# Self parts of a graph layer summed by TensorE instead of VectorE, and degree sums cut into five pieces

## The chip, the cores and the metric

The kernel runs on one core of a Trainium2 chip. The metric is the device time of the core in microseconds. Five engines work side by side, each on its own queue in order: TensorE (PE; its weight loads are listed as PEld), VectorE (DVE), ScalarE (ACT), GpSimd (POOL) and SyncE (SP), which only issues transfers. Semaphores order them against each other.

## The reference

Four graph layers follow each other on 625 nodes with 512 features and 10000 edges, each with a residual sum and a layer norm. Only the first block is changed. It sums, for every node, the messages of its edges and a self part, whose weights depend on the type of the node (three relations, three node types):

```python
xr = jnp.einsum('nd,rde->rne', x, W_rel)
msg = xr[edge_type, edge_src] + b_rel[edge_type]
agg = jax.ops.segment_sum(msg, edge_dst, num_segments=N_NODES)
xs = jnp.einsum('nd,tde->tne', x, W_self)
h_self = xs[node_type, jnp.arange(N_NODES)] + b_self[node_type]
return jax.nn.relu(h_self + agg)
...
x = _layernorm(x + _L0_gnn_ref(...), axis=-1)
```

The second block averages over neighbours, so it needs each node's number of edges (its degree).

## The kernel before

Nodes lie in five row blocks of 125. Edges are sorted on the chip into 83 tiles of up to 128 edges whose targets lie in one row block. The messages `xr` were written to memory earlier, and POOL gathers the 128 rows of a tile by indirect transfers, up to 38 tiles ahead.

The stage in question is a loop over these 83 tiles (`for i, t in enumerate(ORDER)` on PE, `for t in range(TE)` on ACT and DVE). For each tile ACT copies the gathered rows to a rounded high part (`m_high`, L1190), DVE makes the low part (`m_low`, L1704), and PE multiplies both by the tile's 0/1 matrix into the open sum of its row block, banks 0 to 4 of PSUM (L909, two matmuls, "a pair" below). High and low parts have `MR` = 4 buffers, so ACT can start on tile t only when PE has done tile t-4. Every fourth tile DVE makes four 0/1 matrices (L1664).

Other work is put between the tiles by hand-written positions:

- **Fills.** Ten products of 12 matmuls, x by `W_self` of types 1 and 2, go into banks 7, 5 and 6 (L806). Each is cut into four pieces of three matmuls, which follow the tiles at `FILL_AT[i]` - 3 to `FILL_AT[i]`. Type 0 was done ahead of the loop and put by ACT, masked by node type, into the rows `H` ("work", L1181).
- **Self sums.** `self_sum(i)` on DVE (L1551), five tiles after a fill, adds the fill times the mask of its type to `H`.
- **Weights.** `W4_AT` to `W7_AT` place the splitting of the next four matrices: four ACT copies (L1106) and four DVE subtractions (L1467) each. The first fill piece waits for all four of `W4_AT`; ACT's first copy of `W7_AT`, at its tile 72, waits for the last fill.
- **Degrees.** After tile 4 (`DEG_AT`) PE makes ten matmuls in plain float32 (L852) that sum the edge counts. Later DVE clips them (L1733, L1734), ACT copies them (L1206), PE transposes them (L859), DVE takes the rest (L1737, L1679 to L1681).

After the last tile PE adds `b_self` by ten matmuls (L923) and hands over the banks one by one. DVE adds `H` (L1806), then relu and the residual (L1809), then statistics; ACT normalizes (L1120), and PE transposes (L698) for the next block's first products (L706).

Of the kernel before, what the change touches and what calls it, by code (L numbers as in the profile page):

```python
# [7 lines left out]
ALU = mybir.AluOpType  # L8
ACT = mybir.ActivationFunctionType
# [11 lines left out]
NT = -(-N // P)  # L21
# [5 lines left out]
R = N // NT  # L27
# [4 lines left out]
TE = (E + NT * (P - 1)) // P  # L32
# [11 lines left out]
MR = 4  # L44
# [5 lines left out]
NREL = 3  # L50
# [3 lines left out]
DP = 34  # L54
# [7 lines left out]
HI, LO = 0, 1  # L62
# [20 lines left out]
for q in range(TL // 2):  # L83
    a, b = LEAD + 3 * q, TF + 2 * q
# [9 lines left out]
DEG_AT = 4  # L94
W4_AT, W5_AT, W6_AT, W7_AT = 10, 24, 50, 72
FIRST_FILL, FILL_STEP = 20, 3
FILL_AT = [-1] * NT + [21 + j * 48 // 9 for j in range((NREL - 1) * NT)]
FBANK = (7, 5, 6)


class Chain:
# [4 lines left out]
    def link(self, ins):  # L106
        self.n += 1
        ins.then_inc(self.sem, 1)
        self.eng.wait_ge(self.sem, self.n)


def build(nc, x, src, dst, etype, ew, ntype, weights, b_rel, b_self, b1_l1, ln_g, ln_b,
# [8 lines left out]
    with ExitStack() as ctx:  # L121
# [3 lines left out]
        def sem(name):  # L125
            return ctx.enter_context(nc.semaphore(name))
# [8 lines left out]
        B = sb("block_in", [P, NT, D])  # L135
# [3 lines left out]
        H = at(h_at, 0, "work", [P, NT, D])  # L139
# [77 lines left out]
        TC = at(a_at, APAD * 4, "counts", [P, NT, N])  # L217
# [31 lines left out]
        BSELF = at(g_at, 14336, "b_self_parts", [NREL, 2, D], F32R)  # L249
# [3 lines left out]
        TYP = at(r_at, 0, "type_onehot", [NREL, N], F32R)  # L253
# [23 lines left out]
        ident = sb("ident", [P, P])  # L277
# [9 lines left out]
        onef = sb("onef", [P, P])  # L287
# [60 lines left out]
        c_out2 = sem("counts_out_by_dve")  # L348
# [11 lines left out]
        ln_ready = sem("ln_ready")  # L360
        self_done = sem("self_done")
        self_out = sem("self_out")
        y_done = sem("y_done")
        y_hi = sem("y_hi")
        y_out = sem("y_out")
# [329 lines left out]
        def _(pe):  # L695
# [149 lines left out]
                mm = close(b)  # L845
            mm.then_inc(c_done, 1)

            def deg_rows():
                pe.wait_ge(c_out2, 3)
                for h in range(2):  # L850
                    for s in range(NT):
                        mm = pe.matmul(ps[0:DP, 5 + h, 0:313 - h], onef[0:R, 0:DP], TC[0:R, s, 313 * h:313 + 312 * h],  # L852
                                       start=s == 0, stop=s == NT - 1)
                mm.then_inc(deg_done, 1)

            def deg_columns():
                pe.wait_ge(dg_made, 1)
                for n in range(NT):
                    mm = pe.transpose(ps[0:R, 6, 4 * n:4 * n + 4], DG[0:4, n * R:(n + 1) * R], ident[0:4, 0:4])  # L859
                mm.then_inc(deg_tr, 1)  # L860
# [35 lines left out]
            for i, t in enumerate(ORDER):  # L896
                if t < TF:
                    if t % PK == 0:
                        wd = word(1, t // PK)
                    d = field(wd, 6 * (t % PK), 7, NT - 1)  # L900
                else:
                    if t == TF or t % PK == 0:
                        rest = rest_word(t // PK)
                    d = field(rest, 6 * (t % PK), 7, NT - 1)
                if i % SK == 0:
                    pe.wait_ge(s0_made, i // SK + 1)
                pe.wait_ge(m_made, i + 1)
                for a in (HI, LO):
                    mm = pe.matmul(ps[0:R, d, :], S[:, i // SK % SR, i % SK, :], M[:, i % MR, a, :],  # L909
                                   start=False, stop=False, skip_group_check=True)  # L910
                mm.then_inc(m_free, 1)
                if i == DEG_AT:
                    deg_rows()
                if i == DEG_AT + 5:
                    deg_columns()
                while done < NREL * NT * KT and FILL_AT[done // KT] - (KT - 1 - done % KT) * 5 // KT <= i:
                    fill(done)
                    done += 1
            assert done == NREL * NT * KT
            pe.wait_ge(small_in, 64)  # L920
            for n in range(NT):
                for a in (HI, LO):
                    mm = pe.matmul(ps[0:R, n, :], TYP[:, n * R:(n + 1) * R], BSELF[:, a, :],  # L923
                                   start=False, stop=a == LO)
                mm.then_inc(agg_done, 1)
            def x_tile(l, n):
                pe.wait_ge(xd_made, NT * l + n + 1)
                transposes(n, H[0:R, n, :])
# [170 lines left out]
        def _(act):  # L1099
# [74 lines left out]
            act.wait_ge(y_done, NREL * NT)  # L1174
            w_highs(3)

            def self_first(n):
                act.wait_ge(self_done, n + 1)
                if n == 0:
                    act.wait_ge(rec_out, 32)  # L1180
                nc.scalar.activation(H[0:R, n, :], ps[0:R, 7, :], ACT.Copy, scale=maskc[0:R, n, 0:1])\  # L1181
                    .then_inc(self_out, 1)

            def m_high(t):
                act.wait_ge(gath[arrival(t)], landed(t))
# [4 lines left out]
                nc.scalar.copy(M[:, t % MR, HI, :], G[place(t)][:, :]).then_inc(m_hi, 1)  # L1190

            for n in range(3):
                self_first(n)
            for t in range(AHEAD):
                m_high(t)
            for n in range(3, NT):
                self_first(n)
            act.wait_ge(c_done, 1)
            for k in range(4):
                nc.scalar.copy(TCB[:, 4 * k:4 * k + PIECES[k], :], counted(k)).then_inc(c_out, 1)  # L1200
            for t in range(TE):
                if t >= AHEAD:
                    m_high(t)
                if t == DEG_AT + 7:
                    act.wait_ge(dg_made, 1)
                    nc.scalar.copy(DGR[:, :], DG[:, :]).then_inc(dgr_made, 1)  # L1206
                if t == W4_AT:
                    act.wait_ge(m_made, GA)
                if t in range(W4_AT, W4_AT + 8, 2):
                    w_high(4, (t - W4_AT) // 2)  # L1210
                if t == W5_AT:
                    act.wait_ge(self_done, NT)
                if t in range(W5_AT, W5_AT + 8, 2):
                    w_high(5, (t - W5_AT) // 2)
                if t == W6_AT:
                    act.wait_ge(self_done, 2 * NT)
# [209 lines left out]
        def _(v):  # L1426
# [120 lines left out]
            def self_sum(i):  # L1547
                t, n = divmod(i, NT)
                v.wait_ge(self_done, i + 1)
                v.wait_ge(self_out, i)  # L1550
                v.scalar_tensor_tensor(out=H[0:R, n, :], in0=ps[0:R, FBANK[i % 3], :], scalar=maskc[0:R, n, t:t + 1],  # L1551
                                       in1=H[0:R, n, :], op0=ALU.mult, op1=ALU.add).then_inc(self_out, 1)
# [160 lines left out]
            for t in range(TE):  # L1713
                if t % SK == 0 and t:
                    g = t // SK
                    if g >= SR:
                        v.wait_ge(m_free, SK * (g - SR + 1))
                    onehots(g)
                if t in range(W4_AT + 4, W4_AT + 12, 2):
                    w_low(4, (t - W4_AT - 4) // 2)  # L1720
                if t >= AHEAD:
                    m_low(t)
                if t - MR - 1 in FILL_AT[NT:]:
                    self_sum(FILL_AT.index(t - MR - 1))
# [6 lines left out]
                if t == DEG_AT + 5:  # L1731
# [3 lines left out]
                if t == DEG_AT + 9:  # L1735
# [3 lines left out]
                if t == DEG_AT + 11:  # L1739
                    degrees()  # L1740
            for i in range(NREL * NT):
                if FILL_AT[i] + MR + 1 >= TE:
                    self_sum(i)

            def stats(rows, n):
                link(v.bn_stats(st[0:R, n, 0, :], rows))
# [56 lines left out]

            def agg_add(n):
                v.wait_ge(agg_done, n + 1)
                link(v.tensor_tensor(H[0:R, n, :], ps[0:R, n, :], H[0:R, n, :], ALU.add))  # L1806

            def agg_stats(n):
                link(v.scalar_tensor_tensor(out=H[0:R, n, :], in0=H[0:R, n, :], scalar=0.0, in1=B[0:R, n, :],  # L1809
                                            op0=ALU.max, op1=ALU.add))  # L1810
                stats(H[0:R, n, :], n)

            v.wait_ge(self_out, 3 * NT)
            normed_rows(0, 0, agg_add, agg_stats)

            def set_lhs(c):
# [257 lines left out]
```

## Time and profile before

| what | value |
|---|---|
| median of 3 runs | 906.75 us (903.98 to 906.91) |
| the profiled execution, its own time | 902.56 us |
| its span in the trace | 900.7 us |
| busy: PE, DVE, ACT, POOL | 805.2, 705.4, 541.8, 276.1 us |
| mean granted TensorE clock | 0.955 of full speed |
| the loop over 83 tiles | about 155.7 to 246.0 us of the span |

The span runs from the first to the last instruction. Busy times say how long an engine worked, not whether anyone waited for it; that is read from the chain of work that ended last, from the idle time ahead of an instruction, and from sums over a stretch.

### The profile page before, as it was taken

What the parts mean: (1) busy time and instruction counts of PE and PEld (TensorE: products, weight loads), DVE (VectorE), ACT (ScalarE), POOL (GpSimd) and SP (SyncE); (2) the same over time, 40 slices, a digit from 0 to 9 for tenths busy, and PEclk for the clock granted to TensorE, in tenths of its full rate; (3) what the DMA queues carried; (4) which work ended last, traced back from release to release, by engine and by line L of the source; (5) the groups of instructions that cost most, each with busy time, mean ns of one, the idle gap of its engine ahead of it and who ended that gap; (6) DMA issues with size and microseconds to landing.
All of it is one profiled execution on the core that took longest, in us unless ns stands there. A gap on an engine that the chain in (4) does not pass through costs nothing.

```text
span 900.7 us, 13364 instructions
## 1 busy us (share of the span) xinstructions
PE 805.2 (89%) x3565; PEld 602.1 (67%) x3565; DVE 705.4 (78%) x1261; ACT 541.8 (60%) x1024; POOL 276.1 (31%) x230
## 2 busy tenths in 40 slices
PE   2979888899879999978998989989999989999895
PEld 1667455477557768755667857777667867769674
DVE  7998844799876968896788768987779777897635
ACT  3278212566654422555787668876778767875646
POOL 3000377677000000036560067500764008620000
PEclk9889899899979899997999999999999999999998
DMA  5323267587262340418883199931997239951101
GB/s 118 105 81 93 90 186 196 170 275 225 89 242 84 125 127 1 145 50 175 193 208 99 54 217 208 210 104 51 223 205 191 86 102 201 223 125 47 47 3 55
DMA packets 61335, 122.22 MB, mean 136 GB/s; under 512 B 9096, under 2 KB 22698, under 8 KB 61269
## 3 DMA queue, kind: packets, MB, share of 16 engines
q0 software_dynamic: 22096, 52.18, 26.7%
q1 hardware_dynamic: 39173, 69.17, 24.7%
q8 instruction: 39, 0.64, 0.3%
q14 instruction: 27, 0.22, 0.1%
HBM read 105.60 MB, written 15.73 MB: 135 GB/s over the span
## 4 chain that ended last, share of the span: by engine, by line
PE 67%; DVE 17%; ACT 10%; issue 3%; DMA 2%; ACTq 0%; SPq 0%; DVEq 0%
PE ps L1050 14%; PE ps L706 12%; PE ps L1027 10%; PE ps L1089 6%; PE ps L1074 6%; PE ps L806 4%; PE ps L963 4%; PE ps L909 3%; DVE z_parts L1956 2%; DVE gathered_parts L1704 2%; PE ps L840 2%; PE ps L698 2%; ACT slot_recs L1151 2%; ACT queued L1303 2%; DVE w L1467 1%
## 5 line engine op out<-in xcount | busy, mean ns | idle before, releaser
L678 POOL DMA_INDIRECT queued<-node_rows,srci x92 | 144.9, 1575 | 211.7 <-DMA node_rows<-work 154.6
L1050 PE MATMUL ps<-z_parts,onehot_dst 128*125 128x512 f32 x664 | 192.6, 401 | 4.9 <-DVE z_parts L1956 2.9
L1956 DVE SCALAR_TENSOR_TENSOR z_parts<-ps,z_parts 128x512 fp32r<-128x512 f32 x216 | 146.7, 689 | 39.6 <-ACT z_parts L1359 34.6
L706 PE MATMUL ps<-w,xT 128*125 128x512 f32 x660 | 172.3, 414 | 5.1 <-DVE w L1467 5.1
L1359 ACT ACTIVATE z_parts<-ps 128x512 fp32r<-128x512 f32 x216 | 127.8, 597 | 56.4 <-PE ps L1027 51.3
L706 PEld LDWEIGHTS ps<-w,xT 128*125 128x125 f32 x660 | 127.6, 197 | 37.3 <-issue 6.8
L1050 PEld LDWEIGHTS ps<-z_parts,onehot_dst 128*125 128x125 f32 x664 | 118.2, 186 | 48.9 <-issue 22.1
L1027 PE MATMUL ps<-x_parts,gather_lhs 128*128 x408 | 132.1, 405 | 6.0 <-DVE z_parts L1956 5.8
L1027 PEld LDWEIGHTS ps<-x_parts,gather_lhs 128*128 128x128 f32 x408 | 75.6, 189 | 31.8 <-issue 15.5
L1956 DVE SCALAR_TENSOR_TENSOR z_parts<-queued,z_parts 128x512 fp32r<-128x512 f32 x116 | 79.6, 686 | 9.6 <-ACT z_parts L1359 9.4
L672 POOL DMA_INDIRECT gathered<-rel_rows,rowi x75 | 75.6, 1008 | 29.0 <-issue 19.8
L1359 ACT ACTIVATE z_parts<-queued 128x512 fp32r<-128x512 f32 x116 | 73.2, 631 | 4.6 <-PE ps L1050 3.8
L1074 PE MATMUL ps<-x_parts,w 128*128 128x312 f32 (+1 forms) x384 | 61.3, 319 | 4.9 <-ACT x_parts L1102 4.9
L1303 ACT ACTIVATE queued<-we_rows,wt 128x512 f32<-128x512 f32 x92 | 62.1, 713 | 3.8 <-DMA we_rows<-in_we 3.8
L1074 PEld LDWEIGHTS ps<-x_parts,w 128*128 128x128 f32 x384 | 58.3, 198 | 6.7 <-issue 4.4
L1190 ACT CAST gathered_parts<-gathered 128x512 fp32r<-128x512 f32 x75 | 45.2, 619 | 28.9 <-PE ps L909 28.7
L687 POOL TENSOR_TENSOR work<-x_cur,be_rows 125x512 f32<-125x512 f32 x5 | 8.3, 1653 | 173.8 <-ACT x_cur L1120 173.8
L909 PE MATMUL ps<-gathered_parts,onehot_dst 128*125 128x512 f32 x166 | 53.6, 427 | 8.0 <-DVE gathered_parts L1704 7.5
L1106 ACT CAST w<-w_stage 128x512 fp32r<-128x512 f32 x88 | 49.6, 617 | 14.9 <-DMA w_stage<-in_weights 13.8
L1467 DVE TENSOR_TENSOR w<-w_stage,w 128x512 fp32r<-128x512 f32 x88 | 56.5, 686 | 1.6 <-ACT w L1106 1.5
L1089 PE MATMUL ps<-w,xT 128*125 128x512 f32 x240 | 57.0, 397 | 0.0
L806 PE MATMUL ps<-w,xT 128*125 128x512 f32 x180 | 55.4, 417 | 1.5 <-ACT work L1181 1.2
(285 smaller groups left out, 1134.0 us busy)
## 6 DMA issues: line engine op xcount, KB each, us to landing
w_stage<-in_weights SPq DMA_DIRECT2D x88, 256.0 KB, 3.8
onehot_dst<-onehot_rows SPq DMA_DIRECT2D x80, 250.0 KB, 5.0
onehot_rows<-onehot_dst SPq DMA_DIRECT2D x20, 250.0 KB, 2.2
gather_lhs<-edge_src_rows SPq DMA_DIRECT2D x8, 432.0 KB, 8.1
node_rows<-work SPq DMA_DIRECT2D x20, 160.0 KB, 2.0
queued<-node_rows,srci POOLq DMA_INDIRECT x116, 6.6
node_rows<-work SPq DMA_DIRECT2D x20, 90.0 KB, 2.0
rel_rows<-rel_rows_out SPq DMA_DIRECT2D x10, 160.0 KB, 2.0
```

The costliest lines, as they stand in the source:

```text
L672: gp.indirect_dma_start(G[place(i)][:, :], None, xr_d, bass.IndirectOffsetOnAxis(ap=rowi[:, t:t + 1], axis=0)).then_inc(gath[arrival(i)], 16)
L678: gp.indirect_dma_start(Q[k % QR][:, :], None, xb_d, row, compute_op=ALU.add)\
L706: mm = pe.matmul(ps[0:R, bank, :], lt[:, a, k, n * R:(n + 1) * R], w[:, b, k, :], start=first and k == 0 and (a, b) == THREE[0], stop=last ...
L806: mm = pe.matmul(ps[0:R, FBANK[i % 3] if t else 7, :], XT[:, a, k, n * R:(n + 1) * R], W[(NREL + t) % 2][:, b, k, :], start=k == 0 and (a, ...
L909: mm = pe.matmul(ps[0:R, d, :], S[:, i // SK % SR, i % SK, :], M[:, i % MR, a, :], start=False, stop=False, skip_group_check=True)
L1027: mm = pe.matmul(ps[:, 5 + t % 3, :], L[:, t, :], XS[:, a, bass.ds(s, 1), :], start=a == HI, stop=a == LO)
L1050: mm = pe.matmul(ps[0:R, d, :], S[:, j // SK % SR, j % SK, :], Z[:, g % ZR, a, :], start=False, stop=False, skip_group_check=True)
L1074: mm = pe.matmul(ps[:, HBANKS[i], 0:HC[h]], W[0][:, a, k, o * P:(o + 1) * P], GT[:, b, k, HC[0] * h:HC[0] * h + HC[h]], start=k == 0 and a ...
L1089: mm = pe.matmul(ps[0:R, n, :], XT[:, a, k, n * R:(n + 1) * R], W[1][:, b, k, :], start=False, stop=k == KT - 1 and (a, b) == THREE[-1])
L1303: nc.scalar.activation(Q[k % QR][:, :], WEB[:, :], ACT.Copy, scale=wt[:, TF + k:TF + k + 1])\
L1359: nc.scalar.activation(Z[:, g % ZR, HI, :], of, ACT.Relu).then_inc(z_hi, 1)
L1956: v.scalar_tensor_tensor(out=Z[:, g % ZR, LO, :], in0=of, scalar=0.0, in1=Z[:, g % ZR, HI, :].bitcast(F32), op0=ALU.max, op1=ALU.subtract) ...
```

## The change

Five things change, all in the stage above.

- Each of the 15 self parts now enters the open sum of its row block on PE: `self_add(i)` multiplies `H` of the block by the identity matrix, in plain float32, into bank 0 to 4. Five of them follow tiles 6, 8, 10, 12 and 14 (type 0), ten follow a fill by eight tiles.
- The masked copy of a fill to `H` is made by ACT for all types (`self_row`), where DVE added it before (`self_sum`). ACT's copy of a later type waits until PE has taken the earlier one out of `H`.
- The bias matmuls move from after the loop to tiles 15 to 19, and five small matmuls close the sums at the end.
- The degree sums are cut: two matmuls after each of tiles 4 to 8 instead of ten after tile 4. What follows them comes four tiles later.
- The addition of `H` after the loop is gone, and relu and residual read PSUM. The fill positions shift slightly (first from 21 to 22, last from 69 to 68).

```diff
-FILL_AT = [-1] * NT + [21 + j * 48 // 9 for j in range((NREL - 1) * NT)]
+FILL_AT = [-1] * NT + [22 + j * 46 // 9 for j in range((NREL - 1) * NT)]
+ADD_AT = [6 + 2 * n for n in range(NT)] + [t + 8 for t in FILL_AT[NT:]]
+BIAS_AT = 15
...
+            def deg_rows(s):
+                if s == 0:
+                    pe.wait_ge(c_out2, 3)
                 for h in range(2):
-                    for s in range(NT):
-                        mm = pe.matmul(ps[0:DP, 5 + h, 0:313 - h], onef[0:R, 0:DP], TC[0:R, s, 313 * h:313 + 312 * h],
-                                       start=s == 0, stop=s == NT - 1)
-                mm.then_inc(deg_done, 1)
+                    mm = pe.matmul(ps[0:DP, 5 + h, 0:313 - h], onef[0:R, 0:DP], TC[0:R, s, 313 * h:313 + 312 * h],
+                                   start=s == 0, stop=s == NT - 1)
+                if s == NT - 1:
+                    mm.then_inc(deg_done, 1)
+
+            def self_bias(n):
+                pe.wait_ge(small_in, 64)
+                for a in (HI, LO):
+                    pe.matmul(ps[0:R, n, :], TYP[:, n * R:(n + 1) * R], BSELF[:, a, :], start=False, stop=False,
+                              skip_group_check=True)
+
+            def self_add(i):
+                pe.wait_ge(self_out, i + 1)
+                pe.matmul(ps[0:R, i % NT, :], ident[0:R, 0:R], H[0:R, i % NT, :], start=False, stop=False,
+                          skip_group_check=True).then_inc(self_in, 1)
...
-                if i == DEG_AT:
-                    deg_rows()
-                if i == DEG_AT + 5:
+                if DEG_AT <= i < DEG_AT + NT:
+                    deg_rows(i - DEG_AT)
+                if i == DEG_AT + 9:
                     deg_columns()
+                if BIAS_AT <= i < BIAS_AT + NT:
+                    self_bias(i - BIAS_AT)
+                if i in ADD_AT:
+                    self_add(ADD_AT.index(i))
...
             for n in range(NT):
-                for a in (HI, LO):
-                    mm = pe.matmul(ps[0:R, n, :], TYP[:, n * R:(n + 1) * R], BSELF[:, a, :],
-                                   start=False, stop=a == LO)
-                mm.then_inc(agg_done, 1)
+                close(n, R).then_inc(agg_done, 1)
...
+            def self_row(i):
+                t, n = divmod(i, NT)
+                act.wait_ge(self_done, i + 1)
+                if i == 0:
                     act.wait_ge(rec_out, 32)
-                nc.scalar.activation(H[0:R, n, :], ps[0:R, 7, :], ACT.Copy, scale=maskc[0:R, n, 0:1])\
-                    .then_inc(self_out, 1)
+                if t:
+                    act.wait_ge(self_in, i - NT + 1)
+                nc.scalar.activation(H[0:R, n, :], ps[0:R, FBANK[i % 3] if t else 7, :], ACT.Copy,
+                                     scale=maskc[0:R, n, t:t + 1]).then_inc(self_out, 1)
...
+                if t - MR - 1 in FILL_AT[NT:]:
+                    self_row(FILL_AT.index(t - MR - 1))
...
-                if t - MR - 1 in FILL_AT[NT:]:
-                    self_sum(FILL_AT.index(t - MR - 1))
...
             def agg_add(n):
                 v.wait_ge(agg_done, n + 1)
-                link(v.tensor_tensor(H[0:R, n, :], ps[0:R, n, :], H[0:R, n, :], ALU.add))
+                link(v.scalar_tensor_tensor(out=H[0:R, n, :], in0=ps[0:R, n, :], scalar=0.0, in1=B[0:R, n, :],
+                                            op0=ALU.max, op1=ALU.add))
 
             def agg_stats(n):
-                link(v.scalar_tensor_tensor(out=H[0:R, n, :], in0=H[0:R, n, :], scalar=0.0, in1=B[0:R, n, :],
-                                            op0=ALU.max, op1=ALU.add))
                 stats(H[0:R, n, :], n)
```

The first place is PE's queue at tile 4. Before, the whole degree sum stands behind the pair of that tile ("counts" are the edge counts; "L909 ISA" is the register work that picks a tile's bank):

```order
L909 MATMUL ps<-gathered_parts,onehot_dst 125x512 x2
L852 MATMUL ps<-counts,onef 34x313 x5
L852 MATMUL ps<-counts,onef 34x312 x5
L720 TENSOR_LOAD packed
L909 REGISTER_ALU
```

In the change, from the second piece of the degree sum on (PE, tiles 5 and 6; pairs are on L924 now, "work" is `H`):

```order
L924 MATMUL ps<-gathered_parts,onehot_dst 125x512 x2
L855 MATMUL ps<-counts,onef 34x313
L855 MATMUL ps<-counts,onef 34x312
L924 REGISTER_ALU x2
L924 ISA
L924 MATMUL ps<-gathered_parts,onehot_dst 125x512 x2
L855 MATMUL ps<-counts,onef 34x313
L855 MATMUL ps<-counts,onef 34x312
L868 MATMUL ps<-work,ident 125x512
```

Two matmuls of the ten now follow each of five tiles, and behind tile 6 the first `self_add` (L868) joins the queue.

The second place is PE's queue among the fills. Before, pairs and fill pieces alternate:

```order
L806 MATMUL ps<-w,xT 125x512 x3
L909 REGISTER_ALU x2
L909 ISA
L909 MATMUL ps<-gathered_parts,onehot_dst 125x512 x2
L806 MATMUL ps<-w,xT 125x512 x3
```

In the change, PE at tiles 29 and 30:

```order
L809 MATMUL ps<-w,xT 125x512 x3
L924 REGISTER_ALU x2
L924 ISA
L924 MATMUL ps<-gathered_parts,onehot_dst 125x512 x2
L868 MATMUL ps<-work,ident 125x512
L809 MATMUL ps<-w,xT 125x512 x3
```

One `self_add` stands between a pair and a piece once in about five tiles.

The third place is ACT's queue where the last fill ends, at its tiles 72 to 74. Before, the copies of gathered rows alternate with the copies of a weight matrix (w):

```order
L1190 CAST gathered_parts<-gathered_134 128x512
L1106 CAST w<-w_stage 128x512
L1190 CAST gathered_parts<-gathered_135 128x512
L1190 CAST gathered_parts<-gathered_136 128x512
L1106 CAST w<-w_stage 128x512
```

In the change (ACT, the same tiles; gathered copies are on L1208, weights on L1121):

```order
L1208 CAST gathered_parts<-gathered_134 128x512
L1121 CAST w<-w_stage 128x512
L1208 CAST gathered_parts<-gathered_135 128x512
L1199 ACTIVATE work<-ps,type_columns 125x512
L1208 CAST gathered_parts<-gathered_136 128x512
```

The last masked copy (L1199) now stands ahead of the gathered copy of tile 74.

## Rows read from the trace of the kernel before

**Rows 1.** The page: the span, and each engine's busy time and share.

```profile
span 900.7 us, 13364 instructions
PE 805.2 (89%) x3565; PEld 602.1 (67%) x3565; DVE 705.4 (78%) x1261; ACT 541.8 (60%) x1024; POOL 276.1 (31%) x230
```

**Rows 2.** Busy time by stretch; columns stand in the first line.

```profile
core 0: us, PE busy (x) PEld busy (x) DVE busy (x) ACT busy (x) POOL busy (x), PEclk, DMA share, GB/s
165.00:175.00 10.00, 7.66 (x27) 3.94 (x27) 8.56 (x17) 8.18 (x15) 6.78 (x4) 0.98 0.29 86
175.00:185.00 10.00, 8.47 (x26) 5.98 (x27) 8.35 (x15) 4.86 (x8) 7.56 (x9) 0.68 0.90 296
195.00:205.00 10.00, 9.80 (x41) 6.94 (x40) 10.00 (x17) 5.69 (x11) 7.56 (x9) 1.00 0.89 297
235.00:245.00 10.00, 6.44 (x20) 2.72 (x19) 9.66 (x17) 8.34 (x15) 0.00 (x0) 1.00 0.14 50
```

**Rows 3.** Chain that ended last, from tile 4 on: start, duration, what.

```profile
158.84 0.72 PE ps L909 x2
159.56 5.38 PE ps L852 x20
...
178.23 0.64 DVE onehot_dst L1664
178.87 0.61 DVE w L1467
...
179.53 1.65 PE ps L806 x3
181.17 0.67 PE ps L909 x2
181.85 0.69 PE ps L806 x3
182.54 0.46 PE ps L909 x2
...
211.91 0.69 DVE gathered_parts L1704
...
222.53 0.61 DVE gathered_parts L1704
```

**Rows 4.** In order of time around the degree sums: idle time and its releaser in brackets.

```profile
161.04 0.74 DVE L1704 TENSOR_TENSOR gathered_parts<-gathered,gathered_parts 128x512 fp32r<-128x512 f32 x1
...
165.69 1.14 ACT L1190 CAST gathered_parts<-gathered 128x512 fp32r<-128x512 f32 x2 [5.14 <-PE ps L909]
166.34 0.69 DVE L1704 TENSOR_TENSOR gathered_parts<-gathered,gathered_parts 128x512 fp32r<-128x512 f32 x1 [4.57 <-ACT gathered_parts L1190]
...
166.95 0.47 DVE L1733 TENSOR_SCALAR deg_four<-ps 34x313 f32<-34x313 f32 x1
...
168.03 0.70 PE L859 MATMUL ps<-ident,deg_four 4*125 4x4 f32 x5
...
170.88 0.80 DVE L1737 TENSOR_TENSOR deg_rows<-deg_four,deg_rows 2x625 fp32r<-2x625 f32 x1
...
173.52 0.16 DVE L1679 COPY deg<-ps 125x5 f32<-125x5 f32 x1
173.72 0.19 DVE L1680 RECIPROCAL rdeg<-deg 125x5 f32<-125x5 f32 x1
```

**Rows 5.** Groups of 181.9 to 234.2: count, busy, mean ns, idle before.

```profile
L806 PE MATMUL ps<-w,xT 128*125 128x512 f32 x117 | 33.5, 394 | 0.0
L1704 DVE TENSOR_TENSOR gathered_parts<-gathered,gathered_parts 128x512 fp32r<-128x512 f32 x50 | 33.1, 690 | 2.9 <-ACT gathered_parts L1190 2.8
L909 PE MATMUL ps<-gathered_parts,onehot_dst 128*125 128x512 f32 x101 | 30.7, 400 | 0.8 <-DVE gathered_parts L1704 0.6 <-issue 0.2
L1551 DVE SCALAR_TENSOR_TENSOR work<-ps,type_columns,work 125x512 f32<-125x512 f32 x9 | 6.7, 742 | 0.0
```

**Rows 6.** In order of time where the fills end.

```profile
233.28 0.85 PE L806 MATMUL ps<-w,xT 128*125 128x512 f32 x3
234.17 0.62 ACT L1106 CAST w<-w_stage 128x512 fp32r<-128x512 f32 x1 [1.18 <-PE ps L806]
235.34 1.29 DVE L1704 TENSOR_TENSOR gathered_parts<-gathered,gathered_parts 128x512 fp32r<-128x512 f32 x2 [1.20 <-ACT gathered_parts L1190]
```

**Rows 7.** Chain that ended last, from the last tiles to the next block.

```profile
240.90 0.60 DVE w L1467
241.50 0.60 DVE gathered_parts L1704
...
244.70 1.32 PE ps L909 x4
246.03 0.66 PE ps L923 x2
...
246.78 0.70 DVE work L1806
247.50 0.70 DVE work L1809
...
256.09 4.62 PE ps L706 x12
```

**Rows 8.** ACT's masked copies of type 0, ahead of the loop: count, busy, mean ns.

```profile
L1181 ACT ACTIVATE work<-ps,type_columns 125x512 f32<-125x512 f32 x5 | 3.4, 687 | 40.5 <-PE ps L806 40.5
```

More of the change, by code:

```diff
@@ L362, in build @@
         self_out = sem("self_out")
+        self_in = sem("self_in")
         y_done = sem("y_done")
@@ L919, in _ @@
             assert done == NREL * NT * KT
-            pe.wait_ge(small_in, 64)
             for n in range(NT):
-                for a in (HI, LO):
-                    mm = pe.matmul(ps[0:R, n, :], TYP[:, n * R:(n + 1) * R], BSELF[:, a, :],
-                                   start=False, stop=a == LO)
-                mm.then_inc(agg_done, 1)
+                close(n, R).then_inc(agg_done, 1)
             def x_tile(l, n):
@@ L1175, in _ @@
             w_highs(3)
-            def self_first(n):
-                act.wait_ge(self_done, n + 1)
-                if n == 0:
+            def self_row(i):
+                t, n = divmod(i, NT)
+                act.wait_ge(self_done, i + 1)
+                if i == 0:
                     act.wait_ge(rec_out, 32)
-                nc.scalar.activation(H[0:R, n, :], ps[0:R, 7, :], ACT.Copy, scale=maskc[0:R, n, 0:1])\
-                    .then_inc(self_out, 1)
+                if t:
+                    act.wait_ge(self_in, i - NT + 1)
+                nc.scalar.activation(H[0:R, n, :], ps[0:R, FBANK[i % 3] if t else 7, :], ACT.Copy,
+                                     scale=maskc[0:R, n, t:t + 1]).then_inc(self_out, 1)
             def m_high(t):
@@ L1192, in _ @@
             for n in range(3):
-                self_first(n)
+                self_row(n)
             for t in range(AHEAD):
@@ L1196, in _ @@
             for n in range(3, NT):
-                self_first(n)
+                self_row(n)
             act.wait_ge(c_done, 1)
@@ L1203, in _ @@
                     m_high(t)
-                if t == DEG_AT + 7:
+                if t - MR - 1 in FILL_AT[NT:]:
+                    self_row(FILL_AT.index(t - MR - 1))
+                if t == DEG_AT + 11:
                     act.wait_ge(dg_made, 1)
@@ L1545, in slot_onehots @@
                 ins.then_inc(so_val, 1)
[L1547 to L1552, printed above, removed]
             v.wait_ge(wp_hi, 1)
@@ L1730, in _ @@
                     w_low(7, (t - W7_AT - 4) // 2)
-                if t == DEG_AT + 5:
+                if t == DEG_AT + 9:
                     v.wait_ge(deg_done, 1)
@@ L1734, in _ @@
                     v.tensor_scalar(DG[:, 313:N], ps[0:DP, 6, 0:312], 1.0, None, ALU.max).then_inc(dg_made, 1)
-                if t == DEG_AT + 9:
+                if t == DEG_AT + 13:
                     v.wait_ge(dgr_made, 1)
@@ L1738, in _ @@
                         .then_inc(dgr_made, 1)
-                if t == DEG_AT + 11:
+                if t == DEG_AT + 15:
                     degrees()
-            for i in range(NREL * NT):
-                if FILL_AT[i] + MR + 1 >= TE:
-                    self_sum(i)
             def stats(rows, n):
@@ L1805, in agg_add @@
                 v.wait_ge(agg_done, n + 1)
-                link(v.tensor_tensor(H[0:R, n, :], ps[0:R, n, :], H[0:R, n, :], ALU.add))
+                link(v.scalar_tensor_tensor(out=H[0:R, n, :], in0=ps[0:R, n, :], scalar=0.0, in1=B[0:R, n, :],
+                                            op0=ALU.max, op1=ALU.add))
             def agg_stats(n):
-                link(v.scalar_tensor_tensor(out=H[0:R, n, :], in0=H[0:R, n, :], scalar=0.0, in1=B[0:R, n, :],
-                                            op0=ALU.max, op1=ALU.add))
                 stats(H[0:R, n, :], n)
-            v.wait_ge(self_out, 3 * NT)
             normed_rows(0, 0, agg_add, agg_stats)
```

2 lines of the change are left out of this document (removed).

## Prediction

> **What bounds the kernel now.** I read the page first: PE is busy 89% of the span and DVE 78% [rows 1]. That is an average over many stages and says nothing of this one, so the table by stretch came next. In the loop the two engines change places. From 165 to 175 us DVE has 8.56 us of work in 10 and PE 7.66, with gaps; from 195 to 205 both are full (9.80 and 10.00); from 235 to 245 DVE has 9.66 and PE only 6.44 [rows 2]. The chain of work that ended last tells which of them the end hangs on: PE through the degree sums (159.56, 5.38 us for 20 records), then DVE up to 179.5 us, PE again, DVE from 211.9 to 223.1 [rows 3], and DVE after the last fill, to 244.7 us [rows 7]. In the second of these DVE stretches PE is nearly full too: from 181.9 to 234.2 us it was idle for 0.8 us in all [rows 5]. So a move of work from DVE to PE gains where DVE is on the chain and loses where PE is, and the question is which stretch is longer.
>
> **Prices.** These are distances in a busy queue, not the listed means, which hold the drain of a pipeline.
> - A pair of L909 takes 0.465 us (0.46 at 182.54) and a fill piece of three 0.695 (0.69 at 181.85) [rows 3]: 0.232 per record of 512 columns.
> - DVE takes 0.60 for a low part or a weight subtraction [rows 7], 0.60 to 0.64 for four 0/1 matrices [rows 3] and, by the same pipelining, about 0.66 for a self sum whose listed mean is 742 ns [rows 5].
> - A masked copy on ACT is listed at 687 ns [rows 8], some 0.60 in a row.
> - The trace has no `self_add`. Its nearest relative is the degree matmul: plain float32, ten calls listed as 20 records, 5.38 us [rows 3], thus 0.54 per call of 313 columns, 1.72 ns per column. At 512 columns that is 0.88 us. Below, it could cost one record of the kind of L909 (0.23) or two (0.465); above, the 125-column weights might not hide behind the matmul before, with 5.98 us of weight loads for 27 records in a half-clocked stretch [rows 2] as the worst case, 0.22 each and two of them: 1.3 us. I take 0.88, because the data type and the two records per call are the same.
>
> The Trainium skill ("FP8 and Floating Point Precision", in its part on FP32) says that true FP32 makes four passes through the array where the reduced form makes one, which speaks against this change. Four passes at this trace's 0.232 are 0.93 us, by the degree row it is 0.88; the sum below would end 0.4 us higher by the page.
>
> **Stretch 1, tiles 0 to 20.** Nothing changes up to 159.56 us. There the degree burst kept PE from the pairs, ACT stood idle for 5.14 us and DVE for 4.57 [rows 4], and afterwards DVE ran as the bound. In the change PE's queue holds, from 159.56 to the end of tile 19: degree sums 5.38, fifteen pairs 6.98, five adds 4.40, five bias pairs 2.33 (at a pair's price) and the degree transposes 0.6 [rows 4], together 19.7, so PE is done at 179.3 at best. DVE meanwhile is never held for 4.6 us, but it may run only four tiles ahead. PE ends tile 9 at 169.0 by the same sums; then tile 13 gets its high part (0.62) and low part (0.69), to 170.4; and what DVE still owes up to its part of the first fill is the two clips 0.8 (two of 0.47, overlapped), six low parts 3.6, two sets of matrices 1.2, four weight subtractions 2.4, L1737 0.8 and the reciprocals 0.4: 9.2 [rows 4], thus 179.6. Both engines arrive together. The first piece then runs at full clock (0.70) and tile 20 follows: 180.9. Before, the piece began at 179.53, took 1.65 because the granted clock averaged 0.68 in 175 to 185 [rows 2], and tile 19 ended at 181.85 [rows 3]; with tile 20 added, 182.3. **Gain 1.4.** If PE still falls to half clock the gain is 0.4; if DVE is ahead all the time (its work from 161.8 us on [rows 4], eleven low parts, three sets, four subtractions and 2.0 for the degrees, is only 12.9), PE's own 179.3 decides and the gain is 1.8.
>
> **Stretch 2, to the last fill.** From there 39 pieces remain (27.1), the pairs of tiles 21 to 68 (48, 22.3), and eight adds (tiles 30 to 65, 7.0): 56.4 us of PE. DVE's sum over the same tiles is 48 low parts, 12 sets and 8 weight subtractions, 41 us, since nine self sums (5.9) are gone; ACT gets nine copies (5.4) on top of idle time. So PE alone sets this stretch. Before, it held 39 pieces and 50 pairs, 50.4, and took 181.85 to 234.13 (end of the last piece at full overlap [rows 6]), 52.3: 1.9 us lost, of which 0.6 was waiting for DVE [rows 5] and 1.3 other small gaps. I keep 1.3. The change ends its last fill at 180.9 + 56.4 + 1.3 = 238.6, against 234.13. **Loss 4.5, stretch 1 included.** What it frees on DVE gains nothing here: the 9 self sums lay beside PE.
>
> **Stretch 3, the last 13 tiles.** DVE is the bound. Before, ACT's weight copy waited 1.18 us for the last fill and DVE's next low part started 1.2 us after it, at 235.34 [rows 6]; the chain then runs 9.6 us over DVE. The change takes one self sum out (0.66). But ACT's last masked copy (0.6) now stands ahead of the high part of tile 74, where DVE had nothing in stock, and a weight copy of 0.52 behind it: DVE waits about 1.0 for two tiles. PE's two adds (1.8) fit into gaps of PE, 6.44 of 10 us busy [rows 2]. **Loss 0.3**; from a gain of 0.7 if ACT hides its copy to a loss of 1.
>
> **The end.** The first bias pair (0.66) and the addition (0.70) stand on the chain between the last pair and the residual [rows 7]. A closing matmul of 16 columns stands for the first; I leave it 0.1. **Gain 1.3.** The four later additions lay beside ACT and PE, which are on the chain from there: PE's next products take 4.62 us for twelve, at half clock, as before [rows 7].
>
> Sum: 4.5 + 0.3 - 1.3 = **3.5 us slower**. Against the profiled execution that is 902.56 + 3.5 = 906.1; that execution is 4.2 us below the median of the runs, so for a median I say 906.75 + 3.5 = 910.2.
>
> **Rivals.**
> 1. *The adds are cheap (two records of 0.23 each).* Stretch 2 loses 3.3 less, stretch 1 gains up to a microsecond more: -0.8 to +0.2, no change, about 906.5. For it: the add is one call like those of a fill. Against it: the degree row, same data type.
> 2. *One record, or the adds overlap the waits between tiles; DVE stays the bound (the other side).* With 0.23 each, stretch 2 costs 51.3 + 1.3 and stretch 1 gains about 3, as DVE alone sets it: last fill at 232.0 to 232.5, end 3 us earlier, 903.5. It decides below about 0.3 us per add. For it: DVE is on the chain in three stretches of the loop and loses ten self sums, 6.6 us. Against it: the price from the degree row, and a PE that was idle for only 0.8 us in the middle [rows 5].
> 3. *The weights of an add don't hide.* 1.3 us per add: eight times 0.4 in stretch 2 and some in stretch 1, +7, 913.5.
> 4. *Stretch 1 gives 1.8 and PE's small gaps of 1.3 vanish.* +1.8, 908.5, no change that can be told.
>
> **Numbers.** My forecast has 0.60; rivals 1 and 4 together 0.22, rival 2 0.11, rival 3 0.07. About 0.3% (2.7 us) is what a measurement of this kernel tells from no change. Within the forecast the sizes of stretches 1 and 3 and the small gaps move it from +1.5 to +6 us (908.2 to 912.8), a quarter of it inside 2.7. Slower: 0.45 + 0.07 = 0.52. Same: 0.15 + 0.20 = 0.35. Faster: 0.11 + 0.02 = 0.13. The range takes in rivals 1 and 4, and of 2 and 3 the halves next to them: 904.5 to 914.0.
>
> **What would show it.** Right: `self_add` as 30 records some 0.43 apart; PE without gaps from 185 to 238; the chain on PE from about 180 to 238; no idle time of 4.6 us on DVE near 165; the first fill piece at full clock near 179.6; the last fill ending near 238.6 and DVE's first operation after the loop 0.5 us behind the last pair. Wrong: adds under 0.4 us, or a chain that still runs over DVE in the middle.

## The result, and the profile after

The change is slower: 909.66 us against 904.60 us, medians of 26 runs each; the ratio is 1.0055, 95% interval 1.0041 to 1.0070, which is 5.0 us (0.0055 x 904.6). One of the change's runs took 1960 us, in a slow state, and the ratio leaves it out. I had forecast 3.5 us and a median of 910.2. The profiled execution of the change has a span of 907.4 us, 6.7 above that of before; one execution can stand 2 us and more from a median (here 902.56 against 904.60, in the run "bias in one row" 902.82 against 907.20), so the size of the whole is taken from medians, and places and the sizes of steps from the trace.

The page of the change: PE gained 8.8 us of work, DVE lost 8.7 (compare [rows 1]).

```profile
span 907.4 us, 13428 instructions
PE 814.0 (90%) x3600; PEld 604.0 (67%) x3600; DVE 696.7 (77%) x1246; ACT 545.7 (60%) x1034; POOL 281.4 (31%) x230
```

Busy time by stretch, with the columns of [rows 2]. PE is now full from 165 to 245 us, DVE no longer:

```profile
165.00:175.00 10.00, 10.00 (x35) 4.98 (x34) 5.46 (x11) 5.65 (x11) 6.37 (x5) 1.00 0.49 140
175.00:185.00 10.00, 10.00 (x28) 4.97 (x29) 9.57 (x18) 4.28 (x8) 8.38 (x6) 0.85 0.68 196
195.00:205.00 10.00, 10.00 (x42) 7.32 (x41) 9.17 (x15) 6.28 (x11) 7.58 (x8) 1.00 0.91 297
235.00:245.00 10.00, 10.00 (x43) 7.48 (x42) 7.01 (x12) 6.56 (x12) 0.00 (x0) 1.00 0.02 6
```

The chain that ended last, where before it changed between engines [rows 3, 7]. It stays on PE from tile 4 to the last fill, and only then goes to DVE. Pairs are L924, degree sums L855, adds L868, bias L863, fills L809:

```profile
159.29 0.71 PE ps L924 x2
160.00 1.17 PE ps L855 x4
161.18 0.66 PE ps L924 x2
...
171.34 0.86 PE ps L868 x2
...
177.08 0.66 PE ps L863 x2
177.73 0.66 PE ps L924 x2
...
181.70 0.92 PE ps L924 x2
182.61 1.14 PE ps L863 x2
183.76 1.57 PE ps L809 x3
185.33 0.85 PE ps L924 x2
186.18 1.28 PE ps L809 x3
187.46 0.85 PE ps L924 x2
188.31 0.95 PE ps L809 x3
...
197.61 0.86 PE ps L868 x2
...
243.05 0.69 PE ps L809 x3
243.74 0.94 PE ps L924 x4
...
254.58 1.33 PE ps L924 x4
255.91 0.08 PE ps L719 x2
255.99 0.69 DVE work L1814
...
264.42 4.14 PE ps L709 x12
```

An add costs 0.86 us. A pair took 0.46 to 0.47 before; here the pairs next to a degree or bias matmul take 0.66, and so do the bias pairs. From just before the first fill to 188.7 us everything takes about twice as long. The granted clock says why, in steps of 2 us (same columns): from 160 us on PE is listed as busy without a break, and at 182 us its clock falls to half speed, the lower of its two levels (1.2 GHz of 2.4).

```profile
178.00:180.00 2.00, 2.00 (x8) 0.87 (x6) 1.97 (x5) 0.81 (x2) 1.39 (x3) 1.00 0.57 167
182.00:184.00 2.00, 2.00 (x5) 0.80 (x4) 2.00 (x5) 0.62 (x1) 1.39 (x3) 0.50 0.77 182
186.00:188.00 2.00, 2.00 (x6) 1.60 (x5) 0.69 (x1) 1.14 (x2) 1.39 (x3) 0.50 0.69 217
```

DVE's long wait at the degree sums [rows 4] is gone, as the cut was to do, but it comes back in parts, since ACT, and behind it DVE, now waits for PE's tiles. Three of DVE's waits, and the wait of ACT behind the second, in order of time:

```profile
164.41 0.69 DVE L1717 TENSOR_TENSOR gathered_parts<-gathered,gathered_parts 128x512 fp32r<-128x512 f32 x1 [1.14 <-ACT gathered_parts L1208]
166.45 0.62 ACT L1208 CAST gathered_parts<-gathered 128x512 fp32r<-128x512 f32 x1 [1.56 <-PE ps L924]
167.10 0.69 DVE L1717 TENSOR_TENSOR gathered_parts<-gathered,gathered_parts 128x512 fp32r<-128x512 f32 x1 [2.00 <-ACT gathered_parts L1208]
171.62 0.69 DVE L1717 TENSOR_TENSOR gathered_parts<-gathered,gathered_parts 128x512 fp32r<-128x512 f32 x1 [2.00 <-ACT gathered_parts L1208]
```

### The profile page after: what moved, and what is told of

The parts are those of the page before. It is cut to its first block, busy times and chain, and to the rows that moved or that the text cites. A ratio compares the mean times of both kernels' runs of the same rounds, so it can differ in the third digit from the quotient of the medians.

```text
span 907.4 us, 13428 instructions
## 1 busy us (share of the span) xinstructions
PE 814.0 (90%) x3600; PEld 604.0 (67%) x3600; DVE 696.7 (77%) x1246; ACT 545.7 (60%) x1034; POOL 281.4 (31%) x230
## 4 chain that ended last, share of the span: by engine, by line
PE 69%; DVE 15%; ACT 10%; issue 3%; DMA 3%; ACTq 0%; SPq 0%; DVEq 0%
PE ps L1065 15%; PE ps L709 11%; PE ps L1042 10%; PE ps L1104 6%; PE ps L1089 5%; PE ps L809 5%; PE ps L924 4%; PE ps L978 2%; PE ps L843 2%; ACT slot_recs L1166 2%; ACT queued L1323 2%; PE ps L701 2%; DVE st L1754 1%; PE ps L868 1%; DVE w L1487 1%
## 5 line engine op out<-in xcount | busy, mean ns | idle before, releaser
L709 PE MATMUL ps<-w,xT 128*125 128x512 f32 x660 | 172.9, 416 | 6.1 <-DVE w L1487 5.1
L1065 PEld LDWEIGHTS ps<-z_parts,onehot_dst 128*125 128x125 f32 x664 | 118.1, 186 | 46.2 <-issue 19.7
L675 POOL DMA_INDIRECT gathered<-rel_rows,rowi x75 | 80.5, 1073 | 27.5 <-issue 18.6
L1717 DVE TENSOR_TENSOR gathered_parts<-gathered,gathered_parts 128x512 fp32r<-128x512 f32 x75 | 50.8, 692 | 22.9 <-ACT gathered_parts L1208 22.7
L1208 ACT CAST gathered_parts<-gathered 128x512 fp32r<-128x512 f32 x75 | 45.3, 618 | 34.3 <-PE ps L924 34.0
L1089 PE MATMUL ps<-x_parts,w 128*128 128x312 f32 (+1 forms) x384 | 59.0, 310 | 5.5 <-ACT x_parts L1117 5.5
L1089 PEld LDWEIGHTS ps<-x_parts,w 128*128 128x128 f32 x384 | 55.6, 189 | 7.9 <-issue 4.4
L809 PE MATMUL ps<-w,xT 128*125 128x512 f32 x180 | 59.4, 440 | 1.2 <-ACT work L1199 1.2
L1121 ACT CAST w<-w_stage 128x512 fp32r<-128x512 f32 x88 | 49.6, 618 | 14.0 <-DMA w_stage<-in_weights 13.9
L1487 DVE TENSOR_TENSOR w<-w_stage,w 128x512 fp32r<-128x512 f32 x88 | 56.4, 685 | 1.7 <-ACT w L1121 1.7
L924 PE MATMUL ps<-gathered_parts,onehot_dst 128*125 128x512 f32 x166 | 55.2, 434 | 2.1 <-DVE gathered_parts L1717 1.6
```

Of the source, the lines that this page charges most:

```text
L675: gp.indirect_dma_start(G[place(i)][:, :], None, xr_d, bass.IndirectOffsetOnAxis(ap=rowi[:, t:t + 1], axis=0)).then_inc(gath[arrival(i)], 16)
L709: mm = pe.matmul(ps[0:R, bank, :], lt[:, a, k, n * R:(n + 1) * R], w[:, b, k, :], start=first and k == 0 and (a, b) == THREE[0], stop=last ...
L809: mm = pe.matmul(ps[0:R, FBANK[i % 3] if t else 7, :], XT[:, a, k, n * R:(n + 1) * R], W[(NREL + t) % 2][:, b, k, :], start=k == 0 and (a, ...
L1065: mm = pe.matmul(ps[0:R, d, :], S[:, j // SK % SR, j % SK, :], Z[:, g % ZR, a, :], start=False, stop=False, skip_group_check=True)
L1089: mm = pe.matmul(ps[:, HBANKS[i], 0:HC[h]], W[0][:, a, k, o * P:(o + 1) * P], GT[:, b, k, HC[0] * h:HC[0] * h + HC[h]], start=k == 0 and a ...
L1487: v.tensor_tensor(W[j % 2][:, LO, k, :], WS[:, k, :], W[j % 2][:, HI, k, :].bitcast(F32), ALU.subtract).then_inc(w_split, 1)
```

## The experiments

All were timed beside the kernel before on the same chip, in five rounds. Ratios are to the kernel before; the change itself has 1.0055.

**No adds.** The self sums go back to DVE, H is added after the loop.

```diff
-                if i in ADD_AT:
-                    self_add(ADD_AT.index(i))
...
+                if t - MR - 1 in FILL_AT[NT:]:
+                    self_sum(FILL_AT.index(t - MR - 1))
```

> The change without its adds on TensorE: the self sums are on VectorE again, five tiles behind a fill, and the addition of H after the loop is back; bias pairs between tiles 15 and 19, the cut degree sums and the new positions stay. Theory A (TensorE is the bound from tile 5 on, and each add costs it 0.86 us in the middle and 0.86 to 1.05 in the first 20 tiles): the first fill piece comes 3 us or more earlier than in the change (there 183.8 us into the span), the stretch from it to the last fill loses 7 us, the end gains 0.7 back: 2 to 5 us below the kernel before, ratio 0.995 to 0.998. Theory B (the adds fit into TensorE's gaps, and the cut degree sums and bias pairs are what costs): still slower than before, ratio 1.003 or more.

Ratio 1.0018 (0.9992 to 1.0044): between the two, though the interval reaches theory B. The stretch of the fills went the way of theory A: from the first piece to the last fill's end 54.5 us, in the change 60.1, so 5.6 of the 7 us expected. But the first piece came later, not earlier, 28.2 us behind the first pair against 27.5. The chain of this run around the bias pairs (L863), and its clock:

```profile
176.12 1.07 PE ps L924 x2
177.20 1.14 PE ps L863 x2
178.34 1.15 PE ps L924 x2
...
185.20 1.57 PE ps L809 x3
```

```profile
174.00:176.00 2.00, 1.68 (x6) 0.58 (x4) 2.00 (x4) 1.64 (x3) 2.00 (x1) 1.00 0.33 114
180.00:182.00 2.00, 2.00 (x5) 0.80 (x4) 1.78 (x3) 0.33 (x2) 1.48 (x2) 0.50 0.90 268
188.00:190.00 2.00, 2.00 (x7) 1.51 (x6) 0.69 (x1) 1.00 (x3) 1.57 (x2) 0.51 0.66 207
```

Without adds the half clock lasted from 176.3 to 190 us. So it comes without the adds too, and the first stretch had a loss of its own. PE had idle parts ahead of the fall here (it was busy for 1.68 of 2 us from 174 us on), which the change had not.

**Bias in one row.**

```diff
-                if BIAS_AT <= i < BIAS_AT + NT:
-                    self_bias(i - BIAS_AT)
+                if i == BIAS_AT + 2:
+                    for n in range(NT):
+                        self_bias(n)
```

> The change with its ten bias matmuls in one row behind tile 17 instead of two behind each of tiles 15 to 19. The work is the same. Theory A (going from matmuls of 128 rows to matmuls of 3 rows and back costs about 0.2 us each way): the ten take 2.3 to 2.6 us in a row, where the five pairs with the pairs of tiles behind them took 6.6 us instead of 4.7; the first fill piece comes about 1.6 us earlier, and the time is 1 to 2 us below the change, ratio to the kernel before about 1.004. Theory B (the long bias pairs are the half clock or waits for gathered rows): the same time as the change, ratio 1.0055.

Ratio 1.0035 (1.0011 to 1.0059), as theory A, though the interval reaches the change. The row is the better evidence: ten bias matmuls take 2.53 us in a row, which with five pairs of tiles at 0.465 makes 4.9, where five pairs of bias and five of tiles at 0.66 each make 6.6. The first piece came 1.5 us earlier than in the change (26.0 against 27.5). The clock still fell, at 182.7 us, so that this piece ran at half speed.

```profile
179.33 2.53 PE ps L863 x10
```

**Degree sums in one burst.** `deg_rows` is the function of before, called at tile 4 alone.

> The change with its degree sums in one burst behind tile 4 again; what follows them stays four tiles later. Theory A (the cut costs eight changes of form at about 0.2 us, 1.5 us of TensorE, and hides VectorE's wait, which is not the bound here): first fill piece up to 1.5 us earlier, time 0 to 1.5 us below the change, ratio to the kernel before 1.004 to 1.0055. Theory B (VectorE's wait of 4.6 us in the burst is what the cut saves): 3 to 4 us slower than the change, ratio 1.009.

Ratio 1.0046 (1.0022 to 1.0070). Not slower than the change, as theory A said: here too the chain stays on PE from the burst to the first piece, and with PE as the bound, sparing DVE's wait is worth nothing.

**Adds in the rounded form.**

```diff
+        identr = at(r_at, 2560, "identr", [P, P], F32R)
+        HQ = at(h_at, 0, "work_r", [P, NT, D], F32R)
...
-                pe.matmul(ps[0:R, i % NT, :], ident[0:R, 0:R], H[0:R, i % NT, :], start=False, stop=False,
+                pe.matmul(ps[0:R, i % NT, :], identr[0:R, 0:R], HQ[0:R, i % NT, :], start=False, stop=False,
```

> The change with its adds in the rounded float32 form that the other matmuls use: ScalarE writes the masked rows rounded, and the identity is rounded too; the self part loses its low part, which is left out. Theory A (an add is priced by its data type): 15 records of 0.23 us in place of 30 of 0.43; the ten later adds save 0.63 each where TensorE is the bound, 5 us up to the last fill, and the five early ones up to 3 more: ratio to the kernel before 0.996 to 1.001. Theory B (an add costs its place in the queue, a wait for ScalarE or a change of weights, whatever its type): adds of 0.6 us or more and a ratio above 1.003.

Ratio 1.0032 (1.0011 to 1.0053): the rows are those of theory A, 15 records, and the stretch of the fills fell to 55.4 us; but the first piece came at 26.9 us, at half clock. In this trace the last pair ends 5.2 us earlier than in the change, in the ratios only 2 us are left. One add in this run's chain:

```profile
195.91 0.23 PE ps L870
```

**Degree sums over 125 columns.**

```diff
-                    mm = pe.matmul(ps[0:DP, 5 + h, 0:313 - h], onef[0:R, 0:DP], TC[...],
+                    mm = pe.matmul(ps[0:R, 5 + h, 0:313 - h], onef[0:R, 0:R], TC[...],
```

> The change with its degree sums made over 125 columns of ones in place of 34, as wide as the pairs of the tiles around them; only rows 0 to 33 of the result are used. Theory A (a matmul of another shape than the one before costs TensorE about 0.2 us): a quarter of the degree sums takes 1.08 us in place of 1.17 and the pair behind it 0.47 in place of 0.66; five of each save 1.4 us, and the time is 1 to 1.5 us below the change, ratio to the kernel before 1.004. Theory B (the long pairs are waits for rows, or the plain float32 type): no row and no time changes, ratio 1.0055.

Ratio 1.0057 (1.0027 to 1.0088): no gain in time that can be told, though theory A's 1.004 lies inside the interval. The rows are theory A's: a piece of the degree sums takes 1.05 in place of 1.17, so the wider matmul is not slower, and the pair behind it is 0.2 us shorter. The saved time was lost again at the bias pairs, which ran at half clock from 178 us on.

```profile
159.18 1.05 PE ps L855 x4
160.23 0.47 PE ps L924 x2
...
179.13 1.14 PE ps L863 x2
180.27 1.15 PE ps L924 x2
```

**One shape.** Degree sums over 125 columns as in the run above, and the bias over all 128 rows, with zeros in rows 3 to 127 of both operands.

```diff
-        BSELF = at(g_at, 14336, "b_self_parts", [NREL, 2, D], F32R)
+        BSELF = at(g_at, 14336, "b_self_parts", [P, 2, D], F32R)
...
-        TYP = at(r_at, 0, "type_onehot", [NREL, N], F32R)
+        TYP = at(r_at, 0, "type_onehot", [P, N], F32R)
```

> As the run with 125 columns of ones, and the bias matmuls over all 128 rows in place of 3, with zeros in the others, so that nearly all matmuls of the first 20 tiles have one shape. Theory A (shape changes cost 0.2 us each, and small matmuls let the clock fall to half at about 182 us): bias pairs and the pairs between them take 0.47 each, TensorE keeps the full clock from 160 us to the first fill piece, which starts 2 to 4 us earlier than in the change; 3 to 5 us below the change, ratio to the kernel before 0.9995 to 1.002. Theory B (neither shape nor clock matter; the adds alone are the loss): ratio 1.005 or more, half clock as in the change.

Ratio 1.0036 (1.0015 to 1.0058): less than theory A expected of the time. In the trace each of its points holds: bias pairs (L867) and the pairs between them take 0.46 to 0.47, the clock stays full, and the first piece begins 24.0 us behind the first pair, 3.5 earlier than in the change. From the run above it differs only in the rows of the bias; there the clock fell at 178 us and stayed at half for 10 us. Chain and clock:

```profile
177.74 0.47 PE ps L867 x2
178.21 0.47 PE ps L928 x2
178.68 0.46 PE ps L867 x2
179.13 0.69 PE ps L813 x3
```

```profile
178.00:180.00 2.00, 1.98 (x9) 1.19 (x9) 2.00 (x5) 1.07 (x2) 1.39 (x3) 1.00 0.88 289
182.00:184.00 2.00, 2.00 (x10) 1.58 (x10) 1.52 (x3) 1.45 (x3) 1.39 (x3) 1.00 0.85 292
```

**Bias after the loop.** `self_bias(n)` stands ahead of each closing matmul.

> The change with its bias matmuls after the loop again, two and a closing one per row block. Theory A (the five pairs cost 4.3 us with their shape changes, and the half clock comes from them): first fill piece about 2 us earlier, where VectorE's last weight subtraction allows it, at the full clock; 0.6 to 0.9 us more at the end; ratio to the kernel before 1.002 to 1.004. Theory B (they cost what the row of before said, 0.47 each, and were hidden behind VectorE): 0.6 us slower than the change, ratio 1.006.

Ratio 1.0051 (1.0027 to 1.0074), between the two. The trace has theory A's first piece, 25.5 us behind the first pair and at the full clock. It kept that clock although PE was idle for half of a slice, where the change lost it with no idle moment listed:

```profile
178.00:180.00 2.00, 1.01 (x4) 0.29 (x2) 1.97 (x4) 1.52 (x3) 1.70 (x2) 1.00 0.62 178
182.00:184.00 2.00, 1.84 (x7) 1.25 (x8) 2.00 (x5) 0.38 (x2) 1.70 (x2) 1.00 0.74 236
```

**One shape, five adds.** The version that the runs pointed to: shapes as in "one shape", self sums of types 1 and 2 on DVE as before, and five adds of the finished rows.

```diff
-ADD_AT = [6 + 2 * n for n in range(NT)] + [t + 8 for t in FILL_AT[NT:]]
+ADD_AT = [70, 72, 74, 76, 78]
...
-                pe.wait_ge(self_out, i + 1)
+                pe.wait_ge(self_out, 2 * NT + i + 1)
```

> A version from what the runs showed: all matmuls of the first 20 tiles in one shape (degree sums over 125 columns, bias over 128 rows with zeros), the ten self sums of types 1 and 2 on VectorE as before, and only five adds, of the finished rows, at tiles 70 to 78, where TensorE waits for VectorE. Theory A (the loss is the adds in the stretch of the fills and the shapes in the first; the end of the change is a gain of 1.4): first fill piece 2 us earlier than in the kernel before, at the full clock, the stretch of the fills 54.6 us as before, the end 1.4 shorter; 3 to 5 us faster than before, ratio 0.995 to 0.997. Theory B (the cut degree sums are worth nothing and adds cost their time anywhere): ratio 1.000 or more.

Ratio 0.9951 (0.9928 to 0.9974), 4.4 us faster than the kernel before and some 9 below the change. The first piece came 22.3 us behind the first pair (23.8 before), the stretch to the last fill took 52.7 (54.6), and from there to the last pair it took 11.9 (11.9). Which part of the gain the cut of the degree sums has, no run tells apart. The chain shows the full-speed piece and the short end:

```profile
177.58 0.47 PE ps L867 x2
178.05 0.69 PE ps L813 x3
...
242.45 0.08 PE ps L723 x2
242.53 0.69 DVE work L1828
...
245.16 0.82 ACT x_cur L1139
```

**One shape, no adds.** The same without adds, H added after the loop.

> As the version with five adds, but with none: the rows are added on VectorE after the loop, as before. The run without adds in the old shapes took 1.0018. Theory A (there the matmuls of 3 rows and the half clock, 13 us long, ate the gain): first fill piece 5 us earlier than in that run, ratio 0.995 to 0.998; the version with five adds is 0.7 us faster still. Theory B (adds were the only loss): ratio as without adds, 1.002.

Ratio 0.9949 (0.9927 to 0.9971): with the shapes mended, taking out the 15 adds is worth 8 us (1.0036 to 0.9949). The 0.7 us expected between the two versions can't be told at this width. Against the run without adds in the old shapes it is 6 us.

**One shape, rounded adds.**

> The change with both causes taken away: matmuls in one shape, and the 15 adds in the rounded form, whose low part is left out. Theory A (the loss of 5 us is the sum of the adds' type and the shapes): adds of 0.23, first piece at 22.5 to 24 us behind the first pair, the stretch of the fills about 55 us, the end 1.4 shorter: ratio 0.994 to 0.998. Theory B (something else is in it): ratio 1.000 or more.

Ratio 0.9975 (0.9950 to 1.0001), as theory A: with both causes gone, the change's loss is gone too. A gain over the kernel before is not shown, as the interval reaches 1.

The runs side by side, in us behind the start of the first pair, each from one trace. In the kernel before, 19 pairs stand ahead of the first piece and 13 behind the last fill; in all the others 20 and 14.

| kernel | first fill piece | last fill ends | last pair ends | ratio of times |
|---|---|---|---|---|
| before | 23.8 | 78.4 | 90.3 | 1 |
| the change | 27.5 | 87.5 | 99.7 | 1.0055 |
| no adds | 28.2 | 82.7 | 94.6 | 1.0018 |
| bias in one row | 26.0 | 85.1 | 97.3 | 1.0035 |
| degree sums in a burst | 27.2 | 86.3 | 98.5 | 1.0046 |
| rounded adds | 26.9 | 82.3 | 94.5 | 1.0032 |
| degree sums over 125 columns | 27.1 | 87.5 | 99.6 | 1.0057 |
| one shape | 24.0 | 81.9 | 94.1 | 1.0036 |
| bias after the loop | 25.5 | 83.5 | 95.7 | 1.0051 |
| one shape, five adds | 22.3 | 75.0 | 86.9 | 0.9951 |
| one shape, no adds | 22.3 | 75.0 | 86.9 | 0.9949 |
| one shape, rounded adds | 23.0 | 76.0 | 88.2 | 0.9975 |

## Why the prediction was right, and where it was wrong

The direction and the bound held: PE became the only engine on the chain up to the last fill. The size as a whole came near, 5.0 us by the medians against 3.5 forecast, in part by luck, since one step missed by more than the whole forecast. By steps, each measured from the end of the step ahead of it:

- **The price of an add** held. 0.88 was taken from the degree row, 0.86 was measured, and the rounded run showed 0.23, so the data type sets it. Four passes, as the Trainium skill ("FP8 and Floating Point Precision", TensorE Precision Notes) has it for true FP32, gave an estimate of 0.93; the measurement, 0.86, is nearer the row's 0.88.
- **Stretch 1 failed: forecast a gain of 1.4, measured a loss of 3.4.** Tile 20 with the first piece ended at 186.18 us of the span, 185.7 if the 0.46 us by which this trace starts its first pair later are taken off, against 182.3 before and 180.9 forecast. The term that was mis-sized is PE's queue up to tile 19, 19.7 us. I had priced the bias pairs and the pairs beside the degree sums like a pair in a row of pairs. Measured: five pieces of the degree sums at 1.17 in place of 1.08, with a 0.2 us longer matmul behind each, 1.4 to 1.5 more; eight bias and tile pairs at 0.66 in place of 0.465, from the one behind the degree transposes on, 1.6 more up to 181.7; the last pair and bias, by shape and half clock together, 1.1; by half clock 0.9 for the first piece and 0.4 for tile 20. Of these 5.4 us the forecast had 0.3 as PE's wait for DVE. The run "one shape" removes the loss ahead of the first piece: this begins 24.0 us behind the first pair, by the forecast 23.9 (179.6 less 155.74). That "the first piece runs at full clock" was part of this step and wrong as well. Before, the clock was at half for as long, 6.8 us from 174.7 on, but DVE was the bound there; in the change PE was, and paid for it.
- **Stretch 2** held in its main term and, by luck, in its sum: 56.4 + 1.3 = 57.7 forecast, 186.18 to 243.74, 57.6, measured, a loss of 5.8 us against the 51.8 of before. The adds took 0.86 each. But the small gaps, put at 1.3, did not come, as PE waited for nobody; in their place the rest of the half clock took 1.2 (two pieces and a pair at 1.28, 0.95 and 0.85 in place of 0.695, 0.695 and 0.465).
- **Stretch 3** held in its number: loss of 0.3 forecast, 0.3 measured (243.74 to 255.91 is 12.17; before, 234.13 to 246.03, 11.90). Its make-up was another. The change's last fill follows tile 68, so 14 tiles are left and not 13, and DVE had 11 low parts to make behind the fill where it had 10. The added wait of 1.0 did not come: DVE's waits behind the last fill sum to 1.18 us, and before it waited 1.20.
- **The end**: 1.3 forecast. From the last pair to ACT's first normalized row it was 4.13 before and 2.71 now, 1.4. The next block's first products took 4.14 in place of 4.62 [rows 7], half a microsecond more, which no step had forecast.

In the profiled executions these sum to 3.4 + 5.8 + 0.3 - 1.4 - 0.5 = 7.6 us up to the end of those products, where the trace has 7.4 (268.56 against 260.71, less the 0.46 that lies ahead of the loop). Of this the span keeps 6.2 (6.7 less 0.46); where the rest is won back was not followed. The medians show 5.0. That the forecast of 3.5 came near is luck in this part: the sum missed stretch 1 by 4.8, and this pair of traces stands further apart than the medians.

Of the rivals, the cheap adds were excluded by the record of 0.86, and the weights that don't hide by the 0.43 between records. Rival 2's condition, about 0.3 us per add, was met by the rounded adds: alone they did not turn the sign (1.0032), and with one shape the ratio came to 0.9975, with an interval that reaches 1. Of rival 4 one half came, PE's gaps vanished, but stretch 1 lost in place of gaining.

How the two causes share the loss stays open. Taken away one by one, shapes and adds gave 1.7 and 2.1 us (1.0036 and 1.0032 against 1.0055), together 7.2 (0.9975). The 3.4 us by which this is more than their sum are not clear of noise: four ratios with 1.3 to 2.3 us each way enter, by my estimate 3.8 together. In the traces the two nearly add up: the last pair ends 5.6 and 5.2 us earlier than in the change, and 11.5 with both.

## What to carry to other kernels

Before work is moved to an engine, sum that engine's queue over the very stretch in which it goes: DVE's ten self sums were free there, beside a full PE, and the five adds in the tail are free where PE waits. Price a matmul by its neighbours too: a narrow one between wide ones cost 0.1 to 0.2 us going in and 0.2 coming out, so put narrow ones in a row, or pad them to the shape around them, which here made them shorter.

## What the runs showed of the hardware

- A change of shape between these matmuls cost about 0.2 us. Behind a matmul of 34 weight columns or 3 rows, a pair took 0.66 in place of 0.465, and an add 1.05 in place of 0.86; padded to 125 columns and 128 rows, a pair took 0.47 (run "one shape"). The Trainium skill ("TensorEngine Tiling (Array Packing)", Key Properties) says that a switch of the tiling mode drains TensorE; the 0.2 us would fit a drain at these places, though no run here shows which mode an instruction has.
- The granted clock fell to half while PE was listed as busy without a break (the change, 160 to 182 us). The Trainium skill ("TensorE: Matmul & The Clock Gate", on HAM oscillation) puts the half clock down to idle gaps of TensorE; in the change it came without one that the profile lists.
- That fall goes with the bias matmuls of 3 rows. In all six runs that have them in the loop, the clock fell while they ran or 1 us behind the last (at 176.3 to 182.7 us), and was half for some 13 us in the run without adds. It did not fall in the run "one shape", which pads them to 128 rows, nor in those with one shape and rounded adds or with the bias after the loop, although PE was busy for only 1.38 and 1.01 of 2 us in a slice of these two. It is not the only cause: in the versions with five adds and with none the clock fell near 171 and 172.5 us, where PE was 1.38 and 1.37 of 2 us busy, with no bias matmul yet. No rule that fits all runs comes out of these rows.
- A plain float32 matmul of 512 columns takes 0.86 us in two records, a rounded one 0.23.
